# The closing slots of a software pipeline, reordered: last linear product ahead of an older feed-forward pair

### What does this kernel compute?

```python
# after attention and layer norm:
h = rmsnorm(x) @ W_in.T + b_in                # "lin" (with its transposes, "turn")
x = layernorm(x + h + depooled_context)       # normalisation of the linear pair
# feed-forward: blocks of 32 columns, each scaled by its largest magnitude / 7.5
q = round_to_fp6_e2m3(x / scale)              # "scale", then "quant"
x = layernorm(x + (q * scale) @ Wf.T + bias)  # "back" (transposes), "ffn", "bias"
```

### What was edited?

The last slot of the last body and the closing get orders of their own. `lin` of pair 7 moves from the closing into the last slot, straight behind `turn` of pair 7 and ahead of `ffn` of pair 3; the normalisation of that slot serves the linear pairs 6 and 7, and that of feed-forward pair 3 moves to the closing. `ffn` of pair 3 and `back` of pair 4 alternate by tile. GpSimd scales pair 6 where VectorE did; VectorE quantises pair 6 whole, as before, and of pair 7 the rounding and the second tile's last two passes, while GpSimd has those of the first tile. `scaled` and `scale` have four buffers in place of two; `grid`, `quantised` and `inv` two in place of one, in the whole stage.

```diff
+SCALED = 4
 def closing_steps(s):
     return (
-        [("quant", -3), ("lin", -1, 0), ("lin", -1, 1), ("means", 0), ("norms", 0), ("scale", -2), ("ffn", -4, 0), ("ffn", -4, 1),
+        [("rest", -3), ("scale", -2), ("ffn", -4, 0), ("means", 0), ("norms", 0), ("bias", -3), ("scale", -1), ("ffn", -4, 1),
          ("back", -3, 0), ("back", -3, 1)],
-        [("bias", -3), ("scale", -1), ("means", 0), ("quant", -2), ("norms", 0), ("ffn", -3, 0), ("ffn", -3, 1),
-         ("back", -2, 0), ("back", -2, 1)],
-        [("bias", -2), ("means", 0), ("norms", 0), ("quant", -1), ("ffn", -2, 0), ("ffn", -2, 1), ("back", -1, 0), ("back", -1, 1)],
-        [("bias", -1), ("means", 0), ("norms", 0), ("ffn", -1, 0), ("ffn", -1, 1)],
-        [("means", 0), ("norms", 0)],
+        [("quant", -2), ("ffn", -3, 0), ("ffn", -3, 1), ("back", -2, 0), ("back", -2, 1), ("bias", -2), ("means", 1), ("norms", 1),
+         ("round", -1), ("rest", -1)],
+        [("ffn", -2, 0), ("ffn", -2, 1), ("bias", -1), ("back", -1, 0), ("back", -1, 1), ("means", 2), ("norms", 2)],
+        [("means", 3), ("norms", 3), ("ffn", -1, 0), ("ffn", -1, 1)],
+        [("means", 4), ("norms", 4)],
     )[s]
+def last_slot():
+    return [("quant", 4), ("lin", 6, 0), ("lin", 6, 1), ("scale", 5), ("turn", 7, 0), ("turn", 7, 1), ("lin", 7, 0), ("lin", 7, 1),
+            ("means", 7), ("norms", 7), ("ffn", 3, 0), ("back", 4, 0), ("round", 5), ("ffn", 3, 1), ("back", 4, 1)]
 def by_vector(mode, step):
-    return mode == "tail" and step in (("scale", -2), ("quant", -2), ("quant", -1))
+    return mode == "tail" and step == ("quant", -2)
...
-        scaled = [sb(f"scaled{r}", [P, PAIR * D]) for r in range(2)]
-        grid = sb("grid", [P, PAIR * D])
-        quantised = sb("quantised", [P, PAIR * D])
+        scaled = [sb(f"scaled{r}", [P, PAIR * D]) for r in range(SCALED)]
+        grid = [sb(f"grid{r}", [P, PAIR * D]) for r in range(2)]
+        quantised = [sb(f"quantised{r}", [P, PAIR * D]) for r in range(2)]
...
-                return [(LIN, 0)] if s == 0 else [(FFN + 1, PAIR)]
+                return [(FFN + 1, PAIR)]
+            if mode == "last" and s == BODY - 1:
+                return [(LIN, 0), (0, PAIR)]
...
-                                pool.wait_ge(product_done, i * order.n + place(mode, ("back", k - 2, PAIR - 1)) + 1)
+                                pool.wait_ge(product_done, i * order.n + place(mode, ("back", k - SCALED, PAIR - 1)) + 1)
...
+                            elif step == ("round", -1):
                                 dve.wait_ge(rounded, pair + 1)
+                                dve.tensor_tensor(q[:, D:2 * D], q[:, D:2 * D], g[:, D:2 * D], ALU.subtract).then_inc(half_ready, 1)
+                                dve.wait_ge(half_ready, 1)
+                                dve.tensor_tensor(in_blocks(y[:, D:2 * D]), in_blocks(q[:, D:2 * D]),
+                                                  scale[k % SCALED][:, NBLK:2 * NBLK].unsqueeze(2).to_broadcast([P, NBLK, BLOCK]),
+                                                  ALU.mult).then_inc(tile_ready, 1)
```

More of the change, by code:

```diff
@@ L57, with __init__ @@
 class Order:
-    def __init__(self, steps, left, tail=None, first=None, added=()):
+    def __init__(self, steps, left, tail=None, first=None, added=(), last=None):
         self.full = {s: n for n, s in enumerate(steps)}
@@ L65, in __init__ @@
         self.tail = {s: n for n, s in enumerate(s for s in tail or steps if (s in left and s in self.full) or s in added)}
-        self.n, self.left, self.left_over = len(steps), len(self.tail) - len(added), left
+        self.n, self.left, self.left_over = len(steps), sum(s in left for s in self.full), left
+        self.last = {s: n for n, s in enumerate(last or steps)}
+        self.more = len(self.last) - self.n
     def place(self, mode, step, back=0):
+        if back and mode == "tail":
+            return self.last[step] - self.left - self.n
         if back:
@@ L75, in place @@
         if mode == "tail":
-            return self.tail[step] - self.left
+            return self.tail[step] - self.left + self.more
+        if mode == "last":
+            return self.last[step] - self.left
         return self.full[step] - self.left
@@ L992, in slot_steps @@
         return closing_steps(s)
+    if mode == "last" and s == BODY - 1:
+        return last_slot()
     lag = {"lin": LIN, "scale": SCALE, "quant": QUANT, "back": BACK, "ffn": FFN}
@@ L1007, in order_of @@
     def order_of(*kinds):
-        return Order([x for x in every["loop"] if x[0] in kinds], left, every["tail"], every["first"])
+        return Order([x for x in every["loop"] if x[0] in kinds], left, every["tail"], every["first"],
+                     last=[x for x in every["last"] if x[0] in kinds])
     GEMM = ("lin", "turn", "ffn", "back")
@@ L1058, in context_and_quantised @@
         var = sb("var", [P, 2 * PAIR])
-        scale = [sb(f"scale{r}", [P, PAIR * NBLK]) for r in range(2)]
-        inv = sb("inv", [P, PAIR * NBLK])
+        scale = [sb(f"scale{r}", [P, PAIR * NBLK]) for r in range(SCALED)]
+        inv = [sb(f"inv{r}", [P, PAIR * NBLK]) for r in range(2)]
         shift = sb("shift", [P, 2 * PAIR])
@@ L1072, in context_and_quantised @@
         biased, means_ready, var_ready, shifted_ready = sem("biased2"), sem("means_ready"), sem("var_ready"), sem("shifted_ready")
+        tile_ready, half_ready = sem("tile_ready"), sem("half_ready")
         rstd_ready, shift_ready, normed2, normed3 = sem("rstd_ready"), sem("shift_ready"), sem("normed2"), sem("normed3")
@@ L1082, in place @@
         def place(mode, step):
-            if step in order.full:
+            if step in (order.last if mode == "last" else order.full):
                 return order.place(mode, step)
@@ L1088, in hi_place, with sums_of, summed @@
         def hi_place(mode, step):
-            if step in hi_order.full:
+            if step in (hi_order.last if mode == "last" else hi_order.full):
                 return hi_order.place(mode, step)
             return hi_order.place(mode, (step[0], step[1] + BODY, *step[2:]), back=1)
+        def sums_of(mode, s, what):
+            late = what == "ffn" and (mode == "tail" or (mode == "last" and s == BODY - 1))
+            return sums[(s + late) % 2]
+        def summed(mode, s):
+            if mode == "last" and s == BODY - 1:
+                return "last", ("lin", s, PAIR - 1)
+            if mode == "tail":
+                return ("last", ("ffn", BODY - FFN - 1, PAIR - 1)) if s == 0 else ("tail", ("ffn", s - FFN - 1, PAIR - 1))
+            lag, _ = norms_of(mode, s)[-1]
+            return mode, ("lin" if lag == LIN else "ffn", s - lag, PAIR - 1)
         def slots_of(mode):
@@ L1135, in _ @@
         def _(pool):
-            wide = lambda a: a[:].unsqueeze(2).to_broadcast([P, PAIR * NBLK, BLOCK])
-            blocks = lambda a: a[:].rearrange("p (b j) -> p b j", j=BLOCK)
+            wide = lambda a: a.unsqueeze(2).to_broadcast([*a.shape, BLOCK])
+            blocks = lambda a: a.rearrange("p (b j) -> p b j", j=BLOCK)
             def body(i, mode):
@@ L1150, in body @@
                             pool.wait_ge(scale_ready, pair + 1)
-                            if mode != "first" or k >= 2:
-                                pool.wait_ge(product_done, i * order.n + place(mode, ("back", k - 2, PAIR - 1)) + 1)
+                            if mode != "first" or k >= SCALED:
+                                pool.wait_ge(product_done, i * order.n + place(mode, ("back", k - SCALED, PAIR - 1)) + 1)
                             for t in TILES:
-                                rows = scaled[k % 2][:, t * D:(t + 1) * D].rearrange("p (b j) -> p b j", j=BLOCK)
+                                rows = scaled[k % SCALED][:, t * D:(t + 1) * D].rearrange("p (b j) -> p b j", j=BLOCK)
                                 of = xs[k % RING][:, t, 0:D].rearrange("p (b j) -> p b j", j=BLOCK)
-                                by = inv[:, t * NBLK:(t + 1) * NBLK].unsqueeze(2).to_broadcast([P, NBLK, BLOCK])
+                                by = inv[k % 2][:, t * NBLK:(t + 1) * NBLK].unsqueeze(2).to_broadcast([P, NBLK, BLOCK])
                                 last = pool.tensor_tensor(rows, of, by, ALU.mult)
@@ L1168, in body @@
                             pool.tensor_tensor(shift[:], neg_mean[:], rstd[:], ALU.mult).then_inc(shift_ready, 1)
-                        elif kind == "quant" and runs(mode, step) and not by_vector(mode, step):
+                        elif kind in ("quant", "rest") and runs(mode, step) and not by_vector(mode, step):
+                            q, some = quantised[k % 2], PAIR - (step == ("rest", -1))
                             pool.wait_ge(rounded, pair + 1)
-                            pool.tensor_tensor(quantised[:], quantised[:], grid[:], ALU.subtract).then_inc(q_ready, 1)
+                            pool.tensor_tensor(q[:, 0:some * D], q[:, 0:some * D], grid[k % 2][:, 0:some * D], ALU.subtract).then_inc(q_ready, 1)
```

(54 more changed lines are left out.)

### Where does the old version spend its time?

One profiled execution on the slowest core, in us unless ns is written; L12 is line 12 of the kernel. 1 busy time (PEld: TensorE's weight loads), 2 busy tenths in 40 slices (PEclk: granted clock), 3 DMA queues, 4 the chain that ended last, 5 costly groups with the idle time before them and its releaser, 6 DMA issues. The chain is left out here.

```text
span 1601.4 us, 29746 instructions
## 1 busy us (share of the span) xinstructions
PE 1555.8 (97%) x11188; PEld 1114.9 (70%) x11188; DVE 1183.0 (74%) x1849; ACT 1117.6 (70%) x1450; POOL 710.4 (44%) x633
## 2 busy tenths in 40 slices
PE   8999999999999999999999999998799999999996
PEld 6756766676676677667667766755578887888884
DVE  5677577668757776875776687898687777777776
ACT  5797678778677776866877786788256565665664
POOL 4233124203403410440341053563288888898885
PEclk9999999999999999999999999999999999999998
DMA  5101102201200220220022022002612222222211
GB/s 176 54 27 41 41 1 80 80 2 54 97 9 2 80 79 2 80 79 1 2 79 80 1 80 80 28 27 62 159 60 82 90 71 81 72 93 72 79 41 66
DMA packets 49176, 95.77 MB, mean 60 GB/s; under 512 B 3552, under 2 KB 3872, under 8 KB 49056
## 3 DMA queue, kind: packets, MB, share of 16 engines
q1 hardware_dynamic: 39776, 76.67, 15.5%
q10 hardware_dynamic: 9280, 17.31, 3.0%
HBM read 60.38 MB, written 33.59 MB: 59 GB/s over the span
## 5 line engine op out<-in xcount | busy, mean ns | idle before, releaser
L793 DVE SCALAR_TENSOR_TENSOR feat<-feat,phases 128x1024 f32<-128x1024 f32 x256 | 301.0, 1217 | 176.6 <-ACT feat L683 176.3
L683 ACT ACTIVATE feat<-phases 128x1024 f32<-128x1024 f32 x256 | 248.3, 1023 | 110.4 <-PE phases L533 95.5
L690 ACT ACTIVATE feat<-feat 128x1024 f32<-128x1024 f32 x256 | 266.0, 1058 | 30.2 <-DVE feat L793 25.5
L396 POOL TENSOR_TENSOR xt_hi<-xt_raw,singles 128x512 fp32r<-128x512 f32 x60 | 68.4, 1170 | 480.7 <-PE bank L525 448.6
L696 ACT ACTIVATE feat<-feat 128x1024 f32<-128x1024 f32 x256 | 258.2, 1050 | 30.0 <-DVE feat L800 29.9
L800 DVE TENSOR_SCALAR feat<-feat 128x1024 int32<-128x1024 int32 x256 | 188.9, 767 | 15.3 <-ACT feat L690 15.0
L418 POOL TENSOR_TENSOR res<-res,bo_all 128x512 f32<-128x512 f32 x60 | 72.4, 1230 | 206.0 <-DMA res<-x 205.8
L621 PE MATMUL kv_sum<-feat,kv_cols 128*32 128x512 f32 x1024 | 123.1, 598 | 1.7 <-issue 1.7
L595 PE MATMUL kv_sum<-feat,v 128*32 128x256 f32 x2048 | 123.8, 382 | 0.0
L523 PE MATMUL bank<-xt_hi,win_hi 128*128 128x512 f32 x256 | 108.3, 423 | 7.9 <-DVE win_lo L745 7.9
L1305 ACT ACTIVATE xs<-xs,shift,rstd 128x512 f32<-128x512 f32 x96 | 71.5, 807 | 63.4 <-POOL shift L1168 63.3
(11 more groups left out here) (219 smaller groups left out, 3602.9 us busy)
## 6 DMA issues: line engine op xcount, KB each, us to landing
normed<-res SPq DMA_DIRECT2D x32, 513.0 KB, 4.6
xt_raw<-xT SPq DMA_DIRECT2D x15, 1024.0 KB, 7.1
res<-x SPq DMA_DIRECT2D x30, 512.0 KB, 4.3
xs<-normed SPq DMA_DIRECT2D x24, 513.0 KB, 3.8
out<-xs ACTq DMA_DIRECT2D x24, 512.0 KB, 2.8
feat<-normed SPq DMA_DIRECT2D x8, 513.0 KB, 3.8
out<-feat ACTq DMA_DIRECT2D x8, 512.0 KB, 2.8
xt_raw<-ctx SPq DMA_DIRECT2D x8, 256.0 KB, 3.5
```

The costliest lines, as they stand in the source:

```text
L683: act.activation(feat[2 * (w % 2) + p][:, 0, :], phases[:, 2 * p:2 * p + 2, :].rearrange("p h n -> p (h n)"), ACT.Identity, bias=ROUND).th ...
L690: act.activation(f[:, 1, :], f[:, 0, :], ACT.Sin, scale=-TWO_PI).then_inc(sin_done, 1)
L793: dve.scalar_tensor_tensor(f[:, 0, :], f[:, 0, :], ROUND, phases[:, 2 * p:2 * p + 2, :].rearrange("p h n -> p (h n)"), ALU.subtract, ALU.s ...
```

### What were the times without the change?

| | |
|---|---|
| time, median of 3 | 1604.01 us |
| span of the profiled execution | 1601.4 us |
| PE busy over the span | 97% |
| PE busy in 1400 to 1570 us of the span | 169.64 of 170 us |
| PE busy in 1570 to 1580 / 1580 to 1590 / 1590 to 1601.4 | 5.23 / 9.27 / 1.54 us |
| granted clock there | 0.83 / 1.00 / 0.77 |
| VectorE busy in 1570 to 1580 | 9.09 us |

### What was predicted before the run?

TensorE was taken to bound the stage until about 1571 us, then the chain of normalisation, quantisation and transposition. -7.0 + 3.5 + 0.7 + 3.6 - 0.7 = about 0, put at +0.5 with contention: 1604.5 us, range 1601.0 to 1607.5.

### Faster or slower?

Slower: a run takes 0.70% more time than it did.

The changed kernel takes 1615.76 us (median of 5 runs, 1614.57 to 1616.69) against 1604.01 us: the ratio is 1.0070, with a 95% interval from 1.0059 to 1.0081. It is slower by 11.7 us.

What follows compares the result with a forecast made beforehand.

Steps and rivals of the forecast that it cites:

- TensorE never waits in the steady slots, so only the end matters: Steady slots: deeper buffers for `scaled`, `grid` and `quantised` free nothing; only what lies behind the last `turn` moves the end.
- A new wait of 3.5 us behind the last `turn`: TensorE before `lin` of pair 7: waits 3.5 us until ScalarE, still normalising, copies `turn_hi`; `ffn` of pair 3 covered this.
- 0.7 us of slow matmuls behind that wait: `lin` of pair 7 behind the new wait: a fallen clock slows matmuls by 0 to 1.5 us, taken as 0.7.
- About 7 us of waits removed: TensorE's closing: waits of 4.77 and 0.39 us, slow transposes (1.97 instead of 0.87) and 0.7 us of slow matmuls go.
- three later ones of 1.2 us in their place: TensorE later on: VectorE hands over pairs 6 and 7 late, giving three waits of about 1.2 us, 3.6 in all.
- about 20: VectorE's work in order from the first `round` to the last half tile: about 20 us.
- 0.7 us saved at the end: End of the closing: the last squares no longer stand behind the previous pair's normalisation, 0.7 us less.
- 0.4 us more for contention: VectorE and GpSimd: some contention between them lifts the forecast from a sum of about 0 to +0.5 us.

### Why was the prediction wrong?

The prediction was 1604.5 us, within 0.2% of before, with a range from 1601.0 to 1607.5; the kernel took 1615.76 us. The cause of the 11.7 us is the new order of the last slot and the closing, mostly: with the orders of before and all other parts of the change the kernel took 1607.28 us, 8.5 us less. The other part of the change, GpSimd's share in pairs 6 and 7 with the deeper buffers, makes the rest: that same kernel took 3.7 us more than the kernel before in the same runs (1603.61 us). In the trace of that kernel TensorE's last transposes start 3.1 us later: 0.7 us are a longer wait for pair 6, 1.2 us slow matmuls behind it, and 1.2 us a longer wait for GpSimd's tile of pair 7. The kernels were not all timed in the same runs, so the two parts add up to 12.2 us and not to 11.7.

- **TensorE never waits in the steady slots, so only the end matters: right.** TensorE is busy for 100.00 us of the 100 us from 1300, as before, and the time from the last `turn` (the transposes of the last linear product, `lin`) to the end grows by 11.4 us.
- **A new wait of 3.5 us behind the last `turn`, because ScalarE still normalises for the slot before: right.** It measured 3.51 us. The wait itself is on the path: with one older feed-forward tile put between `turn` and `lin` it fell to 0.79 us and the kernel took 1613.27 us.
- **0.7 us of slow matmuls behind that wait: wrong in size.** `lin`'s first tile took 5.65 us for work that the second did in 2.96 us, at a granted clock of 0.51: 2.7 us, above the 1.5 us that was taken as the most. With TensorE fed useless products in the wait, the clock stayed at 1.00 and the kernel took 1613.52 us, 2.2 us less. The Trainium skill, TensorE: Matmul & The Clock Gate, "Part 1: The HAM clock gate", says that the engine falls back to 1.2 GHz when it has been idle; the trace agrees, with 0.43 us from matmul to matmul behind the wait where 0.23 us is usual.
- **About 7 us of waits removed, and three later ones of 1.2 us in their place: the step that failed on TensorE's side.** The 7 us themselves were about right (1.97 us for the slow transposes is from the timeline and 0.87 us from the chain; in the timeline transposes at full speed take 1.03 to 1.10 us, a difference of 0.2 us). But the wait for the pair that VectorE quantises whole, pair 6, was not removed: it is 3.47 us, where it was 4.77 us, and 1.6 us of slow matmuls still follow (the next tile takes 4.31 us, from 1584.98 to 1589.29, against 2.72 us). With the waits for pairs 5 and 7 (0.54 and 1.16 us) that is 5.2 us of waits and 1.6 us of slow matmuls. One more hand-over from transposes to ScalarE's copy than before adds 0.6 us: with it 1.43 us pass from the first transpose to the next product (1583.55 to 1584.98), without it 0.79 (1551.63 to 1552.42 before). Together 7.4 us, for 3.6 us in the sum: 3.8 us too little.

  The sum took the old wait away whole and then guessed at the new ones, instead of asking what the shared normalisation does to pair 6. Its rows are normalised 14.9 us after the last `turn` starts before (1560.2), and 21.7 us after it in the changed kernel (1569.0), as they wait for `lin` of pair 7. VectorE meanwhile was idle for 4.67, 2.20, 1.70 and 1.09 us between 1553 and 1565.2 us, with pair 5 ready to be rounded from 1556.5 us and rounded only from 1565.76. Then VectorE had all of its work at once: from that rounding to the last half tile it needed 25.1 us (to 1590.86), where the prediction had about 20, and the three long passes over pair 6 took 2.36, 2.18 and 1.95 us beside GpSimd, where 1.23 us is usual. With the covering tile between `turn` and `lin`, pair 5's normalisation put ahead of TensorE's work on pairs 6 and 7, and this rounding put earlier, the kernel took 1608.17 us, against 1609.87 us without the rounding; the intervals of the two overlap, and only the traces (61.3 against 62.6 us from the last `turn`) support it. VectorE in the changed kernel:

```profile
1557.69 0.75 DVE L1375 SCALAR_TENSOR_TENSOR xs<-xs,bank 128x512 f32<-128x512 f32 x1 [4.67 <-PE bank L1267]
...
1560.65 0.75 DVE L1375 SCALAR_TENSOR_TENSOR xs<-xs,bank 128x512 f32<-128x512 f32 x1 [2.20 <-PE bank L1267]
...
1565.76 0.68 DVE L1420 TENSOR_SCALAR grid<-scaled 128x1024 int32<-128x1024 int32 x1
```

- **0.7 us saved at the end: wrong in sign, and the largest miss.** The time behind TensorE's last matmul grew from 9.8 to 14.3 us. The prediction looked at the last two normalisations and not at the list ahead of them: pair 5's stands behind `back` of pair 7, so three of 5.24 us each queue on ScalarE. The last squares still wait for the normalisation ahead of them, and start 6.1 us behind TensorE's end. With pair 5's put ahead the kernel took 1612.93 us, 2.8 us less; the queue began only 3.2 us earlier, as pair 4's normalisation then stood ahead of it.

The three misses, 2.0, 3.8 and 5.2 us, with the 0.1 us to which the terms of the sum add up (the forecast had 0.4 us more for contention), make 11.1 us, and the traces show 11.4 us. The covering tile and the earlier normalisation together gave 1609.87 us: 5.9 us of the 8.5 us that the orders cost. With the earlier rounding too it is 7.6 us, though that last step isn't clear of the noise. What the shared normalisation costs alone was not run. The kernel with all three mendings keeps it and took 0.9 us more than the one with the old orders (1608.17 and 1607.28 us), so little seems left for it once the steps around it stand right; the later rows of pair 6 are read from the traces only. Nor were the buffers run without the moved work, so that they are free is shown only for the steady slots, and the 3.7 us are not split between the two by a run.

### What carries over to other kernels?

When a product is moved right behind its own transposition, look up when the copying engine is free, and count the wait twice over: once as it is (3.5 us here), and once as the slow matmuls behind it (2.7 us here). In the closing of a pipeline the last engine to run need not be the one that was full in the loop. Here ScalarE's normalisations queue behind the last product, 5.24 us each, so place the small steps of finished pairs ahead of the waits for unfinished ones, and look at the whole queue: putting one ahead gave 2.8 us, not 5.24. Joining two steps makes the older one as late as the younger, and what follows can then meet all at once, as VectorE's work did in this trace.

### What did the runs show of the hardware?

- How long TensorE runs slowly doesn't follow the length of the wait in these traces. Behind a wait of 4.77 us before, the granted clock was 0.51 for 3.4 us; behind 3.51 us after, it was 0.51 for 5.7 us. Behind the later wait of 3.47 us the eight transposes still ran at full speed (1.09 us), and the matmuls from 1584.98 on were slow. Shorter waits can do it too: with pair 5's normalisation ahead, a wait of 1.08 us, the transposes and a wait of 0.63 us were followed by a tile of 4.43 us, while 1.16, the transposes and 0.34 us in the changed kernel were followed by one of 2.80 us. So a wait taken out at one place can bring slow matmuls at another.
- VectorE and GpSimd slow each other. VectorE's addition over 128 x 1024 takes 1.23 us alone and 2.36 us beside GpSimd's bias rows, and GpSimd's two scaling passes take 4.01 us in place of 2.05 us. A pass of VectorE over one input (L1420) takes 1.21 us beside GpSimd's bias rows and 0.68 us at 1565.76. The rows of the changed kernel, both engines:

```profile
1576.94 2.36 DVE L1425 TENSOR_TENSOR quantised<-scaled,grid 128x1024 f32<-128x1024 f32 x1
1579.33 2.18 DVE L1430 TENSOR_TENSOR quantised<-quantised,grid 128x1024 f32<-128x1024 f32 x1
1581.55 1.95 DVE L1432 TENSOR_TENSOR scaled<-quantised,scale 128x1024 f32<-128x1024 f32 x1
...
1586.21 1.21 DVE L1420 TENSOR_SCALAR grid<-scaled 128x1024 int32<-128x1024 int32 x1
...
1572.87 2.05 POOL L1191 TENSOR_TENSOR scaled<-xs,inv 128x512 f32<-128x512 f32 x2
...
1576.92 3.51 POOL L1214 TENSOR_TENSOR xs<-xs,bf_all 128x512 f32<-128x512 f32 x2
1580.39 4.01 POOL L1191 TENSOR_TENSOR scaled<-xs,inv 128x512 f32<-128x512 f32 x2
```

The Trainium skill, GPSIMD Engine Reference, "1. Specifications", says that GpSimd shares its SBUF interfaces with VectorE and that they contend when a VectorE instruction has two SBUF inputs or runs in a 2-port performance mode; the rows of the passes with two inputs agree.
